# Two of eight one-hots per chunk made on ScalarE in a graph-attention edge phase

## Chip, cores and metric

The kernel runs on one core of a Trainium2 chip. The metric is the device time of one execution in microseconds; the time before is 2601.37 us, the median of three runs (2599.82 to 2601.80).

## What is computed

A layer of a graph network on 6250 nodes of 256 features with 100,000 edges, sorted by target: a four-head attention over the edges, a linear-attention mix and a feed-forward part per node, and then a mixture of eight experts. Only the edge attention is touched by the change:

```python
qi = q[dst]; kj = k[src]; vj = v[src]
alpha = jnp.sum(qi * kj, axis=-1) / jnp.sqrt(jnp.float32(D))
m = jax.ops.segment_max(alpha, dst, num_segments=n)
ex = jnp.exp(alpha - m[dst])
denom = jax.ops.segment_sum(ex, dst, num_segments=n)
out = jax.ops.segment_sum((ex / (denom[dst] + 1e-16))[..., None] * vj, dst, num_segments=n)
```

## The kernel before

Phases follow each other: node projections, tables for the edge steps, the edge phase (some 420 to 1675 us of the span), a dense phase, the experts, and the combination. The edge phase works on 440 steps of 256 edges (two columns of 128 edges on the partitions, so that an edge is a lane of one of two halves `j`). All edges of a step point into one tile of 125 target nodes. Eight steps make a chunk (`SPC`), 55 chunks the phase (`NCH`). Chunks 5 to 49 are run by a hardware loop of nine turns with five chunks each, the rest is written out.

One step takes this way:

- GpSimd gathers the key and value rows of the sources by an indirect DMA, one per half, into a ring `kv` of twenty steps (line 998); a place is free again when ScalarE has weighted it (`weighted`).
- VectorE compares the target rows, laid along the columns, with the partition number: `onehotT` (line 1026), a 125x256 matrix. TensorE multiplies the tile's queries with it: `query_rows` (line 1207), six matmuls into `pq`. VectorE multiplies by the keys (`score_step`, line 1034) and sums over the features of a head (`score_sum`, line 1040).
- When the eight steps of a chunk are scored, a softmax stage takes the running maxima per target by scans, over all engines: TensorE transposes scores and marks (line 1231, 1234), ScalarE copies the marks (`e_marksT`, line 1164), VectorE scans (1062 to 1089) and subtracts (`e_seg`, line 1093), ScalarE takes the exponential (line 1170), TensorE transposes it back.
- ScalarE multiplies the values by the exponentials (`weight`, line 1149: eight instructions of 128x65 per step into `wv`). VectorE makes the second one-hot (`onehot`, line 1018): for both halves at once it compares a row of 0 to 124 (`iota`) with the edge's target row (`st.row`), 128x250 into a ring `oh` of four steps. TensorE sums the weighted values into the tile with it (`sum_step`, line 1218), four matmul records per step, and VectorE adds that to the accumulator `slots` (`add_step`, line 1055).

Each engine runs its own list, in the order in which the code is written. In body `k` of an engine the three chunks `k+1`, `k` and `k-1` are at work: the scores of `k+1`, the softmax stage of `k`, the weights and sums of `k-1`. VectorE's step `s` of a body is: scores of step `s-1` of the next chunk, `onehotT` two steps ahead, `onehot` of step `s` of the chunk behind, the add of its step `s-2`, and then the piece of the softmax stage that belongs to `s` (scans at 2, rows at 3, `e_seg` at 4). ScalarE's step `s` is the weights of step `s` of the chunk behind, with the copies of `e_marksT` behind step 1 and the exponential behind step 5. Engines tell each other by semaphores that count steps or chunks: `sum_step` waits for `weighted` and `onehot`; whoever writes into `oh` waits until the sum four steps earlier is done (`summed`).

Of the kernel before, what the change touches and what calls it, by code (L numbers as in the profile page):

```python
# [21 lines left out]
ACT = mybir.ActivationFunctionType  # L22
# [5 lines left out]
P = 125  # L28
NT = N // P
EP = 128  # L30
# [24 lines left out]
SPC = 8  # L55
# [3 lines left out]
OR = 4  # L59
# [7 lines left out]
RING = 5  # L67
KVR = 20
WR = 4
QP = 3  # L70
PITCH = QP * D // 2
QL = 5
# [4 lines left out]
def ds(start, size):  # L77
    return bass.ds(start, size)


def wait(eng, sem, value):

    if isinstance(value, int) and value <= 0:
        return
    eng.wait_ge(sem, value)  # L85
# [105 lines left out]
def node_phase(nc, c, used, x, w, kv_d, s1_d, qm_d, q_d):  # L191


    with ExitStack() as ctx:
        def sb(name, shape, dt=F32):
            return ctx.enter_context(nc.sbuf_tensor("n_" + name, shape, dt))
# [21 lines left out]
        qr = sb("qr", [P, GU, D])  # L218
        qp = sb("qp", [P, 2 * GU, QP, D], BF16)
        eq = sb("eq", [P, 2, D])  # L220
# [477 lines left out]
def chunk_bodies(eng, body):  # L698


    for c in range(-1, RING):
        body(Chunk(0, c))
    turns = NCH // RING - 1
    with eng.Fori(1, turns) as i:
        for u in range(RING):
            body(Chunk(i, u))
    for c in range(RING * turns, NCH + 2):
        body(Chunk(0, c))
# [198 lines left out]
def edge_phase(nc, c, st, kv_d):  # L907
# [6 lines left out]
    with ExitStack() as ctx:  # L914
        def sb(name, shape, dt=F32):
            return ctx.enter_context(nc.sbuf_tensor("e_" + name, shape, dt))

        def ps(name):
            return ctx.enter_context(nc.psum_tensor("e_" + name, [128, 512], F32))

        def sem(name):
            return ctx.enter_context(nc.semaphore("e_" + name))
# [4 lines left out]
        oh = sb("oh", [EP, OR, 2, P])  # L927
        ohT = sb("ohT", [P, OR, 2, EP], BF16)
        prod = sb("prod", [EP, 2, D])
# [12 lines left out]
        scale = sb("scale", [P, H])  # L942
        wv = sb("wv", [EP, WR, 2, SLOT])
        pq = [ps(f"pq{b}") for b in range(2)]
# [14 lines left out]
        RBO = RB0  # L959

        s_gath = [sem(f"rows_in{r}") for r in range(KVR // 2)]
        names = ("gather_go", "onehot", "onehotT", "query_rows", "prod", "scored",
                 "marks_set", "marks", "scoreT", "marksT", "fwd_own", "ends", "fwd_rows", "carries", "bwd_own",
                 "upto", "sums", "bwd_rows", "segmax", "shifted", "exped", "maxrow", "exT", "ex",
                 "fixarg", "fixexp", "fixrow", "fixcol", "scale", "rescaled", "weighted", "summed", "added", "link", "turn_go")
        S = {n: sem(n) for n in names}
# [39 lines left out]
        def _(dve):  # L1006
# [7 lines left out]

            def onehot(k, s):

                wait(dve, S["summed"], k.c * SPC + s - OR + 1)
                dve.tensor_tensor(oh[:, s % OR, :, :], c.iota[0:EP, 0:P].unsqueeze(1).broadcast_to([EP, 2, P]),  # L1018
                                  st.row[:, ds((k.c * SPC + s) * 2, 2)].unsqueeze(2).broadcast_to([EP, 2, P]),
                                  ALU.is_equal).then_inc(S["onehot"], 1)  # L1020
# [118 lines left out]
        @block.scalar  # L1139
        def _(act):  # L1140
            def weight(k, s):

                q = k.c * SPC + s
                act.wait_ge(S["ex"], k.c + 1)
                wait(act, S["summed"], q - WR + 1)
                w4 = wv[:, k.place(s, WR), :, :].rearrange("p j (h v) -> p j h v", h=H)
                for j in range(2):
                    for h in range(H):
                        m = act.activation(w4[:, j, h, :], kv[:, k.place(s, KVR), j, D + h * VH:D + (h + 1) * VH],  # L1149
                                           ACT.Copy, scale=ex[:, k.ring, h, 2 * s + j:2 * s + j + 1])  # L1150
                m.then_inc(S["weighted"], 1)

            def softmax_stage(k, s):
                if s == 0:
                    wait(act, S["fixarg"], k.c)
                    wait(act, S["scoreT"], k.c)
                    act.activation(marks[:, :, :, 0:T],
                                   st.breaks[:, :, ds(k.c * T, T)].unsqueeze(2).broadcast_to([EP, 2, H, T]),
                                   ACT.Copy).then_inc(S["marks"], 1)
                if s == 1:  # L1160
                    act.wait_ge(S["scoreT"], k.c + 1)
                    wait(act, S["shifted"], k.c)
                    for f in range(2):
                        m = act.activation(marksT[:, f, :], marksP[:, f, :], ACT.Copy,
                                           accum_out=mark_sum[:, f:f + 1])
                    m.then_inc(S["marksT"], 1)

            def softmax_exp(k):
                act.wait_ge(S["shifted"], k.c + 1)
                act.activation(seg[:, :], seg[:, :], ACT.Exp, scale=HD ** -0.5).then_inc(S["exped"], 1)  # L1170

            def softmax_kept(k):
                act.wait_ge(S["exT"], k.c + 1)
                act.activation(ex[:, k.ring, :, :].rearrange("p h t -> p (h t)"), exT, ACT.Copy
                               ).then_inc(S["ex"], 1)
                act.wait_ge(S["fixarg"], k.c + 1)
                wait(act, S["fixcol"], k.c - 1)
                act.activation(fix[:, 2, :], fix[:, 1, :], ACT.Exp, scale=HD ** -0.5).then_inc(S["fixexp"], 1)

            def body(k):  # L1180
                prv = k.plus(-1)
                for s in range(SPC):
                    if prv.step(s):
                        weight(*prv.step(s))
                    if s == 5 and k.within(0, NCH):
                        softmax_exp(k)
                    if s == 7 and k.within(0, NCH):
                        softmax_kept(k)
                    if k.within(0, NCH):
                        softmax_stage(k, s)  # L1190

            act.wait_ge(S["marks_set"], 1)
            chunk_bodies(act, body)

        @block.tensor
        def _(pe):
            def query_rows(k, s, n):

                q = k.c * SPC + s
                if isinstance(q, int) and q in (0, NT // QL):  # L1200

                    pe.wait_ge(st.q_in[0 if q == 0 else 1], 32 if q == 0 else 32 * (QL - 1))
                pe.wait_ge(S["onehotT"], q + 1)
                wait(pe, S["prod"], q - 1)
                for j in range(2):
                    for part in range(QP):
                        m = pe.matmul(pq[s % 2][0:EP, j * D:(j + 1) * D], ohT[:, s % OR, j, :],  # L1207
                                      c.slots[:, ds(n + 1, 1), part * D // 2:(part + 1) * D // 2]
                                      .rearrange("p a d -> p (a d)").bitcast(BF16), start=part == 0, stop=part == QP - 1)
                m.then_inc(S["query_rows"], 1)  # L1210

            def sum_step(k, s):
                q = k.c * SPC + s
                pe.wait_ge(S["weighted"], q + 1)
                pe.wait_ge(S["onehot"], q + 1)
                wait(pe, S["added"], q - 1)
                for j in range(2):
                    m = pe.matmul(pa[s % 2][0:P, 0:SLOT], oh[:, s % OR, j, :], wv[:, k.place(s, WR), j, :],  # L1218
                                  start=j == 0, stop=j == 1)
                m.then_inc(S["summed"], 1)  # L1220
# [43 lines left out]
            def body(k):  # L1264
                nxt, prv = k.plus(1), k.plus(-1)
                for s in range(SPC):
                    if nxt.within(0, NCH):
                        n = pe.value_load(st.tile[0:1, ds(nxt.c * SPC + s, 1)], min_val=0, max_val=NT - 1)
                    if nxt.within(0, NCH):
                        query_rows(nxt, s, n)  # L1270
                    if s == 6 and k.within(0, NCH):
                        exp_back(k)
                    if s == 1 and prv.within(1, NCH):
                        pe.wait_ge(S["fixrow"], prv.c)
                        wait(pe, S["scale"], prv.c - 1)
                        pe.wait_ge(S["onehot"], prv.c * SPC + 1)
                        pe.matmul(growT, oh[0:1, 0, 0, :], fix[:, 2, :], start=True, stop=True
                                  ).then_inc(S["fixcol"], 1)
                    if k.within(0, NCH):
                        softmax_stage(k, s)  # L1280
                    if prv.step(s - 1):
                        sum_step(*prv.step(s - 1))
# [868 lines left out]
def build(nc, w, out):  # L2151
    kv_d = nc.dram_tensor("kv_rows", (N, ROW), F32, kind="Internal").ap()
    s1_d = nc.dram_tensor("skip_rows", (N, D), F32, kind="Internal").ap()
    qm_d = nc.dram_tensor("mixq_rows", (N, D), F32, kind="Internal").ap()
    q_d = nc.dram_tensor("query_parts", (N, QP * D), BF16, kind="Internal").ap()
    with ExitStack() as ctx:
# [34 lines left out]
```

## Time and profile before

| what | value |
|---|---|
| median of three runs | 2601.37 us |
| profiled execution | 2596.55 us |
| its span, first to last instruction | 2594.4 us |
| mean granted TensorE clock | 0.920 |
| HBM read and written | 336.59 MB and 70.71 MB |

The span is what the rows further down measure; the profiled execution's own time is 2.15 us longer. Times in the rows are us from the start of the span unless a column says ns. PE is TensorE, PEld its weight load, DVE VectorE, ACT ScalarE, POOL GpSimd; a q behind an engine's name is its sequencer. "[3.42 <-DVE e_seg L1093]" behind a row says that the engine sat idle for 3.42 us before it, until VectorE's line 1093 was done.

### The profile page before, as it was taken

To read this page: it belongs to the slowest core of one execution; us is meant where nothing else is said; L and a number is where in the kernel's file an instruction comes from. 1 tells how busy PE (TensorE), PEld (TensorE's weight loads), DVE (VectorE), ACT (ScalarE), POOL (GpSimd) and SP (SyncE) were. 2 spreads that over 40 slices of the span, in tenths; PEclk is the share of its full clock that TensorE was granted. 3 is DMA by queue.
4 is the path that set the end of the run, shared out by engine and by line. 5 is a ranking of instruction groups with operands and counts; after the bars stand their busy time and mean duration, and the time that the engine had idled before them with its cause. 6 is when DMAs were issued, how large, how long until landed. Compare 5 with 4: busy or idle time off the path is not lost. (4 is left out here: it accounts for less than half of the span.)

```text
span 2594.4 us, 54008 instructions
## 1 busy us (share of the span) xinstructions
PE 2049.0 (79%) x10080; PEld 1422.6 (55%) x10081; DVE 1986.4 (77%) x6027; ACT 1334.1 (51%) x4876; POOL 1461.9 (56%) x1664
## 2 busy tenths in 40 slices
PE   7999855788787787877878787659999996588880
PEld 3444433455555555555545555448888885366660
DVE  5777433899999999999999999638888886344446
ACT  2333310577777777777777777714444442122220
POOL 3555203777676676766667677126777777244440
PEclk9999976899999999998899999879999998799995
DMA  4555229887777777777777777252222222233339
GB/s 136 158 156 156 79 60 211 234 230 224 208 223 208 208 225 208 222 207 214 217 209 222 211 222 225 62 169 64 70 70 71 62 79 54 75 98 92 100 85 299
DMA packets 229810, 410.08 MB, mean 158 GB/s; under 512 B 55496, under 2 KB 139948, under 8 KB 229600
## 3 DMA queue, kind: packets, MB, share of 16 engines
q0 software_dynamic: 97024, 259.51, 35.7%
q1 hardware_dynamic: 109402, 121.42, 15.5%
q10 hardware_dynamic: 23174, 27.16, 4.0%
q14 instruction: 178, 1.46, 0.2%
q8 instruction: 32, 0.52, 0.1%
HBM read 336.59 MB, written 70.71 MB: 157 GB/s over the span
## 5 line engine op out<-in xcount | busy, mean ns | idle before, releaser
L998 POOL DMA_INDIRECT e_kv<-kv_rows,e_idx x880 | 837.7, 952 | 378.2 <-issue 193.4
L1149 ACT ACTIVATE e_wv<-e_kv,e_ex 128x65 f32<-128x65 f32 x3520 | 864.0, 337 | 22.5 <-issue 22.5
L1218 PE MATMUL e_pa<-e_wv,e_oh 128*125 128x260 f32 x1760 | 517.0, 419 | 42.2 <-DVE slots L1055 28.2
L1207 PE MATMUL e_pq<-slots,e_ohT 125*128 x2640 | 409.6, 292 | 72.4 <-DVE e_ohT L1026 53.9
L1207 PEld LDWEIGHTS e_pq<-slots,e_ohT 125*128 125x128 bf16 x2640 | 245.2, 102 | 258.6 <-issue 193.4
L1218 PEld LDWEIGHTS e_pa<-e_wv,e_oh 128*125 128x125 f32 x1760 | 315.1, 200 | 118.5 <-ACT e_wv L1149 65.2
L1034 DVE TENSOR_TENSOR e_prod<-e_pq,e_kv 128x512 f32<-128x512 f32 x440 | 297.5, 676 | 24.6 <-DMA e_kv<-kv_rows,e_idx 20.6
L1040 DVE TENSOR_REDUCE e_score<-e_prod 128x8 f32<-128x512 f32 x440 | 298.5, 678 | 4.4 <-issue 3.3
L1915 POOL DMA_INDIRECT expert_rows<-m_y,m_dest x108 | 127.5, 1180 | 188.8 <-DVE m_y L1997 181.9
L1055 DVE SCALAR_TENSOR_TENSOR slots<-slots,e_keep,e_pa 125x260 f32 x440 | 209.4, 476 | 14.2 <-PE e_pa L1218 8.3
L1769 PE MATMUL d_pffn<-d_W,d_fT 128*125 128x256 f32 x800 | 186.6, 382 | 0.0
L1018 DVE TENSOR_TENSOR e_oh<-iota,e_row 128x250 f32<-128x250 f32 x440 | 178.2, 405 | 3.0 <-issue 2.2
L1795 PE MATMUL d_ph<-d_hT,d_W 128*128 128x250 f32 x800 | 173.1, 374 | 0.0
L1769 PEld LDWEIGHTS d_pffn<-d_W,d_fT 128*125 128x125 f32 x800 | 147.2, 189 | 20.1
L1795 PEld LDWEIGHTS d_ph<-d_hT,d_W 128*128 128x128 f32 x800 | 142.4, 189 | 27.0
L1450 POOL DMA_INDIRECT token_rows<-d_tok,d_idx x100 | 126.5, 1265 | 28.9 <-issue 25.7
L1026 DVE TENSOR_SCALAR e_ohT<-e_rb,lane 125x256 bf16<-125x256 bf16 x440 | 134.3, 306 | 9.8 <-DMA e_rb<-step_rows 9.8
L1725 ACT ACTIVATE d_fT<-d_ph,d_bf 128x250 f32<-128x250 f32 x200 | 93.8, 469 | 89.4 <-PE d_ph L1795 89.4
L1984 DVE TENSOR_TENSOR m_hid<-m_pu,x_be 125x256 f32<-125x256 f32 x108 | 45.9, 425 | 109.4 <-PE m_pt L2053 44.0
L2031 ACT ACTIVATE m_hid<-m_hid 125x256 f32<-125x256 f32 x108 | 45.0, 417 | 164.3 <-DVE m_hid L1984 164.3
L2062 PE MATMUL m_pu<-x_We,m_tkT 128*125 x432 | 118.5, 397 | 0.5 <-issue 0.5
L1170 ACT ACTIVATE e_seg<-e_seg 68x128 f32<-68x128 f32 x55 | 17.0, 309 | 184.9 <-DVE e_seg L1093 184.9
(289 smaller groups left out, 3429.6 us busy)
## 6 DMA issues: line engine op xcount, KB each, us to landing
e_rb<-step_rows SPq DMA_DIRECT2D x110, 256.0 KB
e_kv<-kv_rows,e_idx POOLq DMA_INDIRECT x880, 3.8
m_tk<-token_rows SPq DMA_DIRECT2D x108, 126.0 KB
kv_rows<-n_kv SPq DMA_DIRECT2D x50, 225.8 KB
f_ya<-expert_rows SPq DMA_DIRECT2D x25, 448.0 KB
query_parts<-n_qp ACTq DMA_DIRECT2D x50, 168.0 KB
slots<-query_parts ACTq DMA_DIRECT2D x5, 1680.0 KB
n_xt<-in_x_dram SPq DMA_DIRECT2D x25, 250.0 KB
```

The source lines that it names most:

```text
L998: pool.indirect_dma_start(out=kv[:, r, j, :], out_offset=None, in_=kv_d[:, :], in_offset=bass.IndirectOffsetOnAxis(ap=idx[:, k.ring, 2 * s ...
L1018: dve.tensor_tensor(oh[:, s % OR, :, :], c.iota[0:EP, 0:P].unsqueeze(1).broadcast_to([EP, 2, P]), st.row[:, ds((k.c * SPC + s) * 2, 2)].un ...
L1026: dve.tensor_scalar(ohT[:, s % OR, :, :], rb[0:P, s // (SPC // 2), s % (SPC // 2), :].rearrange("p (j e) -> p j e", j=2), c.lane[0:P, 0:1] ...
L1034: dve.tensor_tensor(prod[:, :, :], pq[s % 2][0:EP, :].rearrange("p (j d) -> p j d", j=2), kv[:, k.place(s, KVR), :, 0:D], ALU.mult).then_i ...
L1040: dve.tensor_reduce(score[:, k.ring, :, 2 * s:2 * s + 2].rearrange("p h j -> p j h"), prod[:, :, :].rearrange("p j (h d) -> p j h d", h=H) ...
L1055: dve.scalar_tensor_tensor(slot, slot, st.keep[:, ds(q, 1)], pa[s % 2][0:P, 0:SLOT], ALU.mult, ALU.add).then_inc(S["added"], 1)
L1149: m = act.activation(w4[:, j, h, :], kv[:, k.place(s, KVR), j, D + h * VH:D + (h + 1) * VH], ACT.Copy, scale=ex[:, k.ring, h, 2 * s + j:2 ...
L1207: m = pe.matmul(pq[s % 2][0:EP, j * D:(j + 1) * D], ohT[:, s % OR, j, :], c.slots[:, ds(n + 1, 1), part * D // 2:(part + 1) * D // 2] .rea ...
L1218: m = pe.matmul(pa[s % 2][0:P, 0:SLOT], oh[:, s % OR, j, :], wv[:, k.place(s, WR), j, :], start=j == 0, stop=j == 1)
L1769: x = pe.matmul(pffn[0:P, t * D:(t + 1) * D], fT[:, f, t * P:(t + 1) * P], W2[:, f, :], start=f == 0, stop=f == NF - 1)
L1795: x = pe.matmul(ph[f % 2][:, 0:2 * P], W1[:, cc, f * 128:(f + 1) * 128], hT[:, cc, :], start=cc == 0, stop=cc == KC - 1)
L1915: pool.indirect_dma_start(out=xp.y_d[:, :], out_offset=bass.IndirectOffsetOnAxis(ap=dest[:, t.place(TU):t.place(TU) + 1], axis=0), in_=y[: ...
```

## The change

The steps of a chunk are divided: steps 2 and 4 (`BY_ACT`) get their `oh` from ScalarE, the other six from VectorE as before. ScalarE has no comparison, so it takes the absolute difference of `iota` and the target row, one instruction per half with the row as bias (`distance`, 128x125 each), and then the larger of 1 minus that and 0, in place for both halves (`onehot`, 128x250): 1 where they are equal and 0 elsewhere, as the rows are whole numbers. The distances stand ahead of the weights of their step, the clip behind them. Two semaphores are new, `distance` (within ScalarE) and `onehot_act` (from ScalarE to TensorE), and the counts of `onehot` go by six a chunk.

```diff
+BY_ACT = (2, 4)
+BY_DVE = tuple(s for s in range(SPC) if s not in BY_ACT)
...
             def onehot(k, s):
 
+                if s in BY_ACT:
+                    return
                 wait(dve, S["summed"], k.c * SPC + s - OR + 1)
...
+            def distance(k, s):
+
+                wait(act, S["summed"], k.c * SPC + s - OR + 1)
+                for j in range(2):
+                    m = act.activation(oh[:, s % OR, j, :], c.iota[0:EP, 0:P], ACT.Abs, scale=-1.0,
+                                       bias=st.row[:, ds((k.c * SPC + s) * 2 + j, 1)])
+                m.then_inc(S["distance"], 1)
+
+            def onehot(k, s):
+                act.wait_ge(S["distance"], k.c * len(BY_ACT) + BY_ACT.index(s) + 1)
+                act.activation(oh[:, s % OR, :, :], oh[:, s % OR, :, :], ACT.Relu, scale=-1.0, bias=1.0
+                               ).then_inc(S["onehot_act"], 1)
+
...
                 for s in range(SPC):
+                    if prv.step(s) and s in BY_ACT:
+                        distance(*prv.step(s))
                     if prv.step(s):
                         weight(*prv.step(s))
+                    if prv.step(s) and s in BY_ACT:
+                        onehot(*prv.step(s))
...
                 pe.wait_ge(S["weighted"], q + 1)
-                pe.wait_ge(S["onehot"], q + 1)
+                if s in BY_ACT:
+                    pe.wait_ge(S["onehot_act"], k.c * len(BY_ACT) + BY_ACT.index(s) + 1)
+                else:
+                    pe.wait_ge(S["onehot"], k.c * (SPC - len(BY_ACT)) + BY_DVE.index(s) + 1)
                 wait(pe, S["added"], q - 1)
```

ScalarE's list of one chunk in the hardware loop, from the copies of the marks to the exponential, before (`e_wv` x8 are the weights of one step; ISA and REGISTER_ALU are the sequencer's own):

```order
L1164 ACTIVATE e_marksT,e_mark_sum<-e_pS 68x128 x2
L85 REGISTER_ALU
L1149 ACTIVATE e_wv<-e_kv,e_ex 128x65 x16
L85 REGISTER_ALU
L1149 ACTIVATE e_wv<-e_kv,e_ex 128x65 x8
L85 REGISTER_ALU
L1149 ACTIVATE e_wv<-e_kv,e_ex 128x65 x8
L1170 ACTIVATE e_seg<-e_seg 68x128
```

The same piece in the changed kernel, its second half (step 4 and on):

```order
L1180 ACTIVATE e_oh<-iota,e_row 128x125
L1180 ISA
L1180 ACTIVATE e_oh<-iota,e_row 128x125
L1153 ACTIVATE e_wv<-e_kv,e_ex 128x65 x8
L1185 REGISTER_ALU
L1186 ACTIVATE e_oh<-e_oh 128x250
L1153 ACTIVATE e_wv<-e_kv,e_ex 128x65 x8
L1174 ACTIVATE e_seg<-e_seg 68x128
```

Two distances stand ahead of the weights of step 4 and the clip behind them, all ahead of the exponential; step 2 has the same three, behind the copies.

VectorE's list at step 4 of a chunk in the loop, before (`e_tile` is read into a register for the add's address):

```order
L1026 TENSOR_SCALAR e_ohT<-e_rb,lane 125x256
L1123 ISA
L1123 TENSOR_LOAD e_tile
L1123 ISA x2
L1040 TENSOR_REDUCE e_score<-e_prod 128x2x4
L1018 ISA
L1018 TENSOR_TENSOR e_oh<-iota,e_row 128x250
L1055 ISA
L1055 SCALAR_TENSOR_TENSOR slots<-slots,e_keep,e_pa 125x260
L1086 COPY e_carry_in<-e_pS 68x2
```

And in the changed kernel:

```order
L1030 TENSOR_SCALAR e_ohT<-e_rb,lane 125x256
L1127 ISA
L1127 TENSOR_LOAD e_tile
L1127 ISA x2
L1044 TENSOR_REDUCE e_score<-e_prod 128x2x4
L1059 ISA
L1059 SCALAR_TENSOR_TENSOR slots<-slots,e_keep,e_pa 125x260
L1090 COPY e_carry_in<-e_pS 68x2
```

The one-hot and its register instruction are gone, and the add stands right behind the reduction.

## Rows read from the trace of the kernel before

**Rows 1.** The page, busy time, share of the span and instructions of each engine.

```profile
PE 2049.0 (79%) x10080; PEld 1422.6 (55%) x10081; DVE 1986.4 (77%) x6027; ACT 1334.1 (51%) x4876; POOL 1461.9 (56%) x1664
```

**Rows 2.** Windows: length, busy us per engine, granted clock, DMA share, GB/s.

```profile
490.00:1630.00 1140.00, 907.32 (x5017) 608.66 (x5015) 1075.95 (x2841) 869.26 (x3730) 788.08 (x829) 0.94 0.76 217
```

**Rows 3.** Waits from 490 to 1630 us: who for whom, total, times, longest.

```profile
POOL e_kv L998 <- ACT e_wv L1149: 173.4, 246, 3.3
ACT e_seg L1170 <- DVE e_seg L1093: 168.3, 51, 3.5
...
PE e_pS L1244 <- DVE e_bwd L1065: 81.3, 45, 1.9
...
DVE e_fix L1106 <- issue: 28.2, 8, 3.9
...
DVE slots L1050 <- DVE e_scale L1110: 11.2, 52, 0.2
...
DVE e_score L1040 <- issue: 3.0, 9, 0.3
DVE e_prod L1034 <- issue: 0.6, 4, 0.2
```

**Rows 4.** Groups by line: count, busy us, mean ns of one, idle before.

```profile
L1149 ACT ACTIVATE e_wv<-e_kv,e_ex 128x65 f32<-128x65 f32 x3520 | 864.0, 337 | 22.5 <-issue 22.5
L1018 DVE TENSOR_TENSOR e_oh<-iota,e_row 128x250 f32<-128x250 f32 x440 | 178.2, 405 | 3.0 <-issue 2.2
L1157 ACT ACTIVATE e_marks<-e_breaks 128x128 f32 x45 | 13.2, 293 | 0.0
L539 ACT ACTIVATE n_qp<-n_qf 125x256 bf16<-125x256 f32 x50 | 20.4, 408 | 0.0
L1725 ACT ACT_TABLE_LOAD x24 | 30.8, 1283 | 0.4
```

**Rows 5.** Timeline of VectorE, one chunk: start us, us, line, operation.

```profile
1053.92 0.67 DVE L1040 TENSOR_REDUCE e_score<-e_prod 128x8 f32<-128x512 f32 x1
1054.51 0.40 DVE L1018 TENSOR_TENSOR e_oh<-iota,e_row 128x250 f32<-128x250 f32 x1
1054.84 0.14 DVE L1110 TENSOR_SCALAR e_scale<-e_pX 125x4 f32<-125x4 f32 x1
...
1060.95 0.69 DVE L1040 TENSOR_REDUCE e_score<-e_prod 128x8 f32<-128x512 f32 x1
1061.55 0.41 DVE L1018 TENSOR_TENSOR e_oh<-iota,e_row 128x250 f32<-128x250 f32 x1
1061.88 0.48 DVE L1055 SCALAR_TENSOR_TENSOR slots<-slots,e_keep,e_pa 125x260 f32 x1
...
1065.59 0.68 DVE L1034 TENSOR_TENSOR e_prod<-e_pq,e_kv 128x512 f32<-128x512 f32 x1
```

**Rows 6.** Lines 1123 and 1055, VectorE's sequencer: count, duration ns min/median/max.

```profile
L1123 DVEq FUSED_REGOPS  x800: 46/190/210, 478.4 to 1673.4; - x160
L1123 DVEq TENSOR_LOAD <-e_tile x440: 299/305/556, 477.8 to 1673.1; - x147
L1123 DVEq SEQ_ASSERT  x440: 23/23/39, 478.6 to 1673.6; - x147
...
L1055 DVEq FUSED_REGOPS  x386: 57/75/81, 478.9 to 1674.9; - x193
```

**Rows 7.** Timeline of ScalarE: the chunk behind a loop turn, then another.

```profile
797.00 0.31 ACT L1170 ACTIVATE e_seg<-e_seg 68x128 f32<-68x128 f32 x1 [2.69 <-DVE e_seg L1093]
...
1042.00 0.31 ACT L1170 ACTIVATE e_seg<-e_seg 68x128 f32<-68x128 f32 x1 [3.43 <-DVE e_seg L1093]
...
1048.64 0.29 ACT L1157 ACTIVATE e_marks<-e_breaks 128x128 f32 x1
1048.84 2.01 ACT L1149 ACTIVATE e_wv<-e_kv,e_ex 128x65 f32<-128x65 f32 x8
...
1052.36 7.76 ACT L1149 ACTIVATE e_wv<-e_kv,e_ex 128x65 f32<-128x65 f32 x32
1063.54 0.31 ACT L1170 ACTIVATE e_seg<-e_seg 68x128 f32<-68x128 f32 x1 [3.42 <-DVE e_seg L1093]
```

**Rows 8.** Timeline of TensorE in the same chunk.

```profile
1043.49 0.88 PE L1207 MATMUL e_pq<-slots,e_ohT 125*128 x6
...
1057.18 0.22 PE L1244 MATMUL e_pS<-ident,e_mark_sum 68*1 68x68 f32 x1 [1.84 <-DVE e_bwd L1065]
...
1057.41 1.30 PE L1218 MATMUL e_pa<-e_wv,e_oh 128*125 128x260 f32 x4
1058.51 1.49 PE L1207 MATMUL e_pq<-slots,e_ohT 125*128 x6
...
1060.51 2.09 PE L1218 MATMUL e_pa<-e_wv,e_oh 128*125 128x260 f32 x4
1062.40 1.49 PE L1207 MATMUL e_pq<-slots,e_ohT 125*128 x6
```

**Rows 9.** Timeline of ScalarE at the end of the phase.

```profile
1653.85 0.30 ACT L1170 ACTIVATE e_seg<-e_seg 68x128 f32<-68x128 f32 x1
...
1658.13 15.44 ACT L1149 ACTIVATE e_wv<-e_kv,e_ex 128x65 f32<-128x65 f32 x64
```

**Rows 10.** Windows of 2 us, columns as in rows 2.

```profile
1042.00:1044.00 2.00, 1.84 (x10) 1.16 (x11) 2.00 (x5) 2.00 (x9) 1.03 (x2) 1.00 0.70 211
...
1060.00:1062.00 2.00, 1.66 (x6) 1.37 (x7) 2.00 (x6) 0.12 (x1) 1.51 (x2) 0.50 0.75 221
```

More of the change, by code:

```diff
@@ L961, in edge_phase @@
         s_gath = [sem(f"rows_in{r}") for r in range(KVR // 2)]
-        names = ("gather_go", "onehot", "onehotT", "query_rows", "prod", "scored",
+        names = ("gather_go", "onehot", "onehot_act", "distance", "onehotT", "query_rows", "prod", "scored",
                  "marks_set", "marks", "scoreT", "marksT", "fwd_own", "ends", "fwd_rows", "carries", "bwd_own",
@@ L1275, in body @@
                         wait(pe, S["scale"], prv.c - 1)
-                        pe.wait_ge(S["onehot"], prv.c * SPC + 1)
+                        pe.wait_ge(S["onehot"], prv.c * len(BY_DVE) + 1)
                         pe.matmul(growT, oh[0:1, 0, 0, :], fix[:, 2, :], start=True, stop=True
```

## The prediction

> **What bounds the kernel now.** I read the page's busy times first [rows 1]: over the whole span VectorE and TensorE look alike, 77% and 79%, and that is an average over stages which differ. The change touches the edge phase alone, so the windows come next [rows 2]. From 490 to 1630 us VectorE is busy 1075.95 of 1140 us (94%), TensorE 80%, ScalarE 76%, GpSimd 69%. The waits of the same stretch [rows 3] say what the other 6% are: VectorE waits 28.2 us at line 1106 for its own instruction stream (the jump at each loop turn, eight times 3.5 us), 11.2 us for its own result at line 1050, 3.6 us in small pieces, and for no other engine and no DMA at all. Everybody else waits for VectorE: ScalarE 168.3 us at the exponential for `e_seg`, TensorE at its transposes, GpSimd for ScalarE's weights. So here a microsecond taken off VectorE shortens the phase by one, until something else ends later. The profiled execution took 2596.55 us (its span is 2594.4 us), 4.8 us less than the median of 2601.37 us. I make the sum against the profiled run and add the 4.8 us back.
>
> **What goes.** VectorE loses two of the eight one-hots of a chunk, those of steps 2 and 4. The group row says 405 ns each [rows 4], but instructions of VectorE overlap, so what the queue gets back is read from start to start [rows 5]: 1054.51 to 1054.84 at step 2 (followed by the scale) and 1061.55 to 1061.88 at step 4 (followed by the add), 0.33 us each. The reduction ahead keeps its place in the queue, 0.60 us from start to start in both places. So a chunk gives back 0.66 us. There are 55 chunks; those whose one-hots run beside a full body (scores of a later chunk on VectorE) are chunks 0 to 52, 53 of them: 53 x 0.66 = 35 us. Bounds: 53 x 2 x 0.405 = 42.9 us if no overlap returns in its place, and 53 x 2 x 0.27 = 28.6 us if a register instruction of the add, which now stands right behind the reduction, pushes it by the 0.06 us such an instruction takes [rows 6].
>
> **What comes, on ScalarE.** Two instructions of 128x125 with a bias read from memory, and one of 128x250 in place, per moved one-hot. No row of before is just that. The weights (128x65, scale from memory) take 337 ns, and 864.0 us for 3520 of them is one every 245 ns, so 92 ns overlap; copies take 293 ns at 128 columns and 408 ns at 256 [rows 4], 0.9 ns for a column. A distance is nearest to a weight with 60 columns more: 337 + 54 = 391 ns, 0.30 us in the queue. The clip is nearest to the 256-column copy: 0.40 us, 0.31 in the queue. Together 0.91 us. From below, if the bias from memory is free and a distance takes its queue as long as the 128-column copy, 0.20 us from start to start [rows 7]: 0.40 and 0.31, 0.71 us. From above, if nothing overlaps and the clip's bias costs what the weight's scale does (about 0.09 us): 0.78 + 0.49 = 1.27 us. I take 0.91, as every row of such instructions in a series overlaps: 1.8 us a chunk (1.4 to 2.5). The added wait of the clip on the second distance stands behind eight weights (some 2 us), so it is over when it is reached; the wait ahead of the distance is the one that the weights of the same step have anyway.
>
> **What hides it.** Both additions lie between the copies of `e_marksT` and the exponential, and there ScalarE has a hole [rows 7]: it starts the weights of steps 2 to 5 at 1052.36, ends them at 1060.12 and then stands 3.42 us until VectorE has `e_seg`. After the change VectorE is there 0.66 us sooner, so 2.76 us are left, and 1.8 us (2.5 at most) go in: the exponential is still released by VectorE. The chunk behind a loop turn has a hole of 2.69 us, 2.03 then: 0.2 us to spare, and 0.5 us late at the upper bound, in eight turns 4 us, which I put in the range only. Behind the distance and the clip on ScalarE stand the weights of steps 2 to 5, later by 0.6 to 1.8 us, and TensorE's sums wait for those and for the clip. At step 2 marks and copies end at 1052.36; two distances, eight weights and the clip end some 2.9 us later, near 1055.3, and TensorE takes that sum at 1057.41, behind a wait of 1.84 us for VectorE's scan [rows 8]. The sums of steps 3 to 5 have more room. GpSimd refills a row of the gather ring when its weight is done. The ring is twenty steps deep and the scores run fifteen steps ahead of the weights by the code, so five steps, over 10 us, lie between such a gather and its use; 1.8 us of that can be spared, and VectorE waited for no gather in the stretch [rows 3].
>
> **Where it isn't hidden.** In the last two bodies VectorE has no more scores to make and ScalarE is the slow one: the exponential of the last chunk at 1653.85 has no idle time ahead of it, and the last 64 weights run in one piece from 1658.13 for 15.44 us [rows 9]. There chunks 53 and 54 pay in full: 2 x 1.8 = 3.6 us (2.8 to 5.1), and what VectorE saves there is worth nothing. No work of the next phase starts before that end, so all of it moves by the net amount.
>
> **Sum.** -34.6 (53 x 2 x 0.327) + 3.6 = -31.0 us: 2596.55 - 31.0 = 2565.5 us, and 2570 us beside the median. Its own range is -42.9 + 2.8 = -40 to -28.6 + 5.1 + 4 = -19.5, that is 2561 to 2582 us.
>
> **A rule against it.** On VectorE the one-hot is one instruction of 405 ns, on ScalarE three of together 0.9 us by the rows above. The Trainium skill, in "ScalarE: Activation LUTs", section "Rules for kernel authors", says to use VectorE and not ScalarE for simple functions such as relu, as it is up to three times as fast per element. As the rows bear out the ratio, were ScalarE's time what counts, the sum would be 110 x (0.91 - 0.33) = +64 us, about 2665 us. I go by the holes of [rows 7], where ScalarE waits for VectorE, and keep the rule's outcome in the second rival.
>
> **The rivals.** First, **the gain is cut at TensorE**. Its lead over VectorE is finite, and in some stretches it runs at 1.2 GHz, the lower of its two clocks (granted clock 0.50 from 1060 to 1062, 1.00 from 1042 to 1044 [rows 10]): there the query rows take 1.49 us for 0.88 and the sums up to 2.09 us for 1.11 [rows 8]. The query rows begun at 1062.40 are ready near 1063.9, VectorE takes them at 1065.59 [rows 5]: 1.7 us of lead in the worst stretch, of which the change takes up to 0.66 us. That speaks against it; for it speaks that a longer stretch at the lower clock would use up the rest. If one of the two steps gains nothing for that reason: -17.3 + 3.6 = -13.7 us, 2588 us. Chance 0.12.
>
> Second, on the other side, **ScalarE becomes the bound**. It is busy 869.26 us in the 52 chunks from 490 to 1630 [rows 2], 16.7 us a chunk, and a chunk away from the loop turns takes 21.5 us (the exponentials at 1042.00 and 1063.54 [rows 7]). Up to 4.8 us a chunk, 2.4 us for one moved one-hot, it only fills its idle time; each 0.1 us more for a one-hot costs 53 x 0.2 = 10.6 us. A table load of 1.28 us [rows 4] ahead of the distances and another for the way back would make 3.47 us of each: 53 x 2.14 = 113 us and 14 us at the tail, some 2728 us. The new order has no such load in the phase, which speaks against it; at 2.7 us, by some cost that no row shows, it would be 32 + 11 = +43 us, 2644 us. Chance 0.07.
>
> Third, **VectorE's sequencer, not its datapath, sets the step**, so that taking an instruction out gives nothing: ahead of each reduction it reads a register from memory (305 ns) and works on it (190 and 23 ns) [rows 6]. For a step that makes some 0.8 us with the others, against 2.1 us of datapath, and only 3.0 us of waits for issue stand at the reduction [rows 3]; I hold it unlikely. It would leave +3.6 us, 2605 us, within what a measurement of this kernel can tell from no change (0.2%, some 5 us). That the work doesn't move at all can be left out: the new order has the two one-hots on the other engine. Chance 0.07.
>
> **How the numbers follow.** Forecast 0.74, TensorE 0.12, sequencer 0.07, ScalarE 0.07. Faster by over 0.2%: 0.74 + 0.12 = 0.86; within 0.2%: 0.07; slower: 0.07. The range is that of the forecast, taken on to the first rival: 2560 to 2590 us.
>
> **What the profile after should show.** VectorE still without a wait for another engine in the edge phase, its busy share near 94%; a chunk away from the loop turns at 20.8 us instead of 21.5; the hole ahead of the exponential at about 0.9 us, still ended by VectorE; distances of about 0.39 and clips of about 0.40 us; ScalarE's busy time up by about 100 us. Wrong I would be if VectorE shows waits for TensorE at lines of the scores or the adds, if the hole ahead of the exponential is gone and the chunk is as long as before, or if the reduction is followed by idle time for issue.

## The result: 44.6 us faster, where 31 were forecast

The changed kernel took 2556.04 us (median of four runs, 2552.74 to 2558.00) where the kernel before took 2600.60 us (2594.75 to 2601.80): a ratio of 0.9835, 95% interval 0.9821 to 0.9849. The forecast was 2570 us in a range of 2560 to 2590; the time lies below it. The profiled execution's span went from 2594.4 to 2550.6 us, 43.8 us less, where the sum had said 31.0.

The page after, the line that answers to [rows 1]:

```profile
PE 2037.4 (80%) x10080; PEld 1407.7 (55%) x10081; DVE 1943.9 (76%) x5917; ACT 1431.0 (56%) x5206; POOL 1470.7 (58%) x1664
```

ScalarE is busy 96.9 us longer (1431.0 against 1334.1; "about 100" was said). The groups by line of the new instructions, beside the weights, with count, busy us and mean ns:

```profile
L1153 ACT ACTIVATE e_wv<-e_kv,e_ex 128x65 f32<-128x65 f32 x3520 | 880.6, 337 | 25.6 <-PE e_pa L1242 13.7 <-issue 11.9
...
L1180 ACT ACTIVATE e_oh<-iota,e_row 128x125 f32<-128x125 f32 x220 | 74.8, 391 | 0.0
L1186 ACT ACTIVATE e_oh<-e_oh 128x250 f32<-128x250 f32 x110 | 44.3, 402 | 0.0
```

The distances took 391 ns and the clips 402 ns: the two sizes estimated from the nearest rows were met. The timeline of ScalarE in one chunk, answering to [rows 7]:

```profile
995.31 0.31 ACT L1174 ACTIVATE e_seg<-e_seg 68x128 f32<-68x128 f32 x1 [0.66 <-DVE e_seg L1097]
...
1005.95 0.68 ACT L1180 ACTIVATE e_oh<-iota,e_row 128x125 f32<-128x125 f32 x2
1006.53 2.02 ACT L1153 ACTIVATE e_wv<-e_kv,e_ex 128x65 f32<-128x65 f32 x8
1008.45 0.40 ACT L1186 ACTIVATE e_oh<-e_oh 128x250 f32<-128x250 f32 x1
1008.75 2.02 ACT L1153 ACTIVATE e_wv<-e_kv,e_ex 128x65 f32<-128x65 f32 x8
1010.66 0.68 ACT L1180 ACTIVATE e_oh<-iota,e_row 128x125 f32<-128x125 f32 x2
1011.24 2.02 ACT L1153 ACTIVATE e_wv<-e_kv,e_ex 128x65 f32<-128x65 f32 x8
1013.16 0.40 ACT L1186 ACTIVATE e_oh<-e_oh 128x250 f32<-128x250 f32 x1
1013.46 2.02 ACT L1153 ACTIVATE e_wv<-e_kv,e_ex 128x65 f32<-128x65 f32 x8
1016.24 0.31 ACT L1174 ACTIVATE e_seg<-e_seg 68x128 f32<-68x128 f32 x1 [0.77 <-DVE e_seg L1097]
1036.88 0.31 ACT L1174 ACTIVATE e_seg<-e_seg 68x128 f32<-68x128 f32 x1 [0.77 <-DVE e_seg L1097]
```

The two distances together take the queue 0.58 us (1005.95 to 1006.53), the clip 0.30 us: 0.88 us for the 0.91 that was estimated. The hole ahead of the exponential is 0.77 us, still ended by VectorE, and the exponentials stand 20.64 and 20.93 us apart. The waits of the edge phase, from 490 to 1590 us, answering to [rows 3] (who for whom, total us, times, longest):

```profile
ACT e_seg L1174 <- DVE e_seg L1097: 42.9, 52, 1.2
...
DVE e_fix L1110 <- issue: 20.4, 8, 3.0
...
DVE slots L1054 <- DVE e_scale L1114: 11.2, 52, 0.2
...
DVE e_score L1044 <- issue: 3.0, 9, 0.4
DVE e_prod L1038 <- issue: 1.5, 9, 0.2
```

VectorE waits for no other engine here, as was said. But one line isn't as before: at the loop turn, where it waits for its own instruction stream, 28.2 us have become 20.4. VectorE's timeline at step 4 of a chunk, answering to [rows 5], has the add right behind the reduction, 0.60 us from start to start:

```profile
1076.11 0.68 DVE L1044 TENSOR_REDUCE e_score<-e_prod 128x8 f32<-128x512 f32 x1
1076.71 0.47 DVE L1059 SCALAR_TENSOR_TENSOR slots<-slots,e_keep,e_pa 125x260 f32 x1
```

Cut by the starts of VectorE's subtraction `e_seg` (once in each of 55 chunks), the 43.8 us lie here. "Away from turns" are the 42 chunks between the third and the 53rd start without a loop turn, "with a turn" the eight others:

| stretch | before | after | difference | forecast |
|---|---|---|---|---|
| 42 chunks away from turns, mean us | 21.416 | 20.703 | -29.9 | -27.5 |
| 8 chunks with a turn, mean us | 25.70 | 23.79 | -15.3 | -5.2 |
| first two chunks and the one from the 53rd start to the 54th | 64.26 | 62.73 | -1.5 | -2.0 |
| the rest, from the 54th start to the last add | 39.36 | 42.74 | +3.4 | +3.6 |
| ahead of the first subtraction, and behind the edge phase | 1385.7 | 1385.3 | -0.4 | 0 |

(The middle columns of the first two rows are means of one chunk; the differences are of all.) The sum missed by 12.8 us, and ten of it stand in the second row: 1.26 us in each of the eight chunks with a turn that the one-hots don't explain.

### The profile page after: what moved, and what is told of

The parts are those of the page before. It is cut to its first block and busy times, and to the rows that moved or that the text cites. A ratio compares the mean times of both kernels' runs of the same rounds, so it can differ in the third digit from the quotient of the medians.

```text
span 2550.6 us, 54831 instructions
## 1 busy us (share of the span) xinstructions
PE 2037.4 (80%) x10080; PEld 1407.7 (55%) x10081; DVE 1943.9 (76%) x5917; ACT 1431.0 (56%) x5206; POOL 1470.7 (58%) x1664
## 5 line engine op out<-in xcount | busy, mean ns | idle before, releaser
L1000 POOL DMA_INDIRECT e_kv<-kv_rows,e_idx x880 | 846.4, 962 | 322.3 <-issue 232.7
L1153 ACT ACTIVATE e_wv<-e_kv,e_ex 128x65 f32<-128x65 f32 x3520 | 880.6, 337 | 25.6 <-PE e_pa L1242 13.7
L1242 PE MATMUL e_pa<-e_wv,e_oh 128*125 128x260 f32 x1760 | 497.7, 407 | 49.4 <-DVE slots L1059 25.4
L1228 PE MATMUL e_pq<-slots,e_ohT 125*128 x2640 | 400.0, 285 | 60.3 <-DVE e_ohT L1030 51.6
L1242 PEld LDWEIGHTS e_pa<-e_wv,e_oh 128*125 128x125 f32 x1760 | 304.5, 193 | 127.8 <-issue 32.7
L1228 PEld LDWEIGHTS e_pq<-slots,e_ohT 125*128 125x128 bf16 x2640 | 236.8, 100 | 247.5 <-issue 186.1
L1059 DVE SCALAR_TENSOR_TENSOR slots<-slots,e_keep,e_pa 125x260 f32 x440 | 209.2, 476 | 18.7 <-PE e_pa L1242 12.8
L1022 DVE TENSOR_TENSOR e_oh<-iota,e_row 128x250 f32<-128x250 f32 x330 | 134.0, 406 | 2.7 <-issue 2.6
L1030 DVE TENSOR_SCALAR e_ohT<-e_rb,lane 125x256 bf16<-125x256 bf16 x440 | 125.5, 286 | 7.6 <-DMA e_rb<-step_rows 7.6
L2086 PE MATMUL m_py<-x_We,m_hidT 128*125 x432 | 111.9, 381 | 0.0
```

What stands on the lines that cost most here:

```text
L1000: pool.indirect_dma_start(out=kv[:, r, j, :], out_offset=None, in_=kv_d[:, :], in_offset=bass.IndirectOffsetOnAxis(ap=idx[:, k.ring, 2 * s ...
L1059: dve.scalar_tensor_tensor(slot, slot, st.keep[:, ds(q, 1)], pa[s % 2][0:P, 0:SLOT], ALU.mult, ALU.add).then_inc(S["added"], 1)
L2086: x = pe.matmul(out, lhsT[:, cc, :], weights[:, ds(e, 1), cc, :].rearrange("p a d -> p (a d)"), start=cc == 0, stop=cc == KC - 1)
```

## Experiments: whose turn, and why it is shorter

Two theories were put to the test: a **stream** theory (VectorE's own instruction list, by its length or by its place in memory, sets the time of the turn) and a **traffic** theory (ScalarE's moved work changes what the others do at the turn). The measure is the gap on VectorE's queue at the loop's branch. The queue's rows of one turn show it, before (count, duration ns, first start):

```profile
L704 DVEq COMPARE_BRANCH  x1: 62/62/62, 1000.7 to 1000.7; - x1
...
L704 DVEq FUSED_REGOPS  x1: 51/51/51, 1005.5 to 1005.5; - x1
```

and after:

```profile
L706 DVEq COMPARE_BRANCH  x1: 63/63/63, 1084.2 to 1084.2; - x1
...
L706 DVEq FUSED_REGOPS  x1: 51/51/51, 1087.4 to 1087.4; - x1
```

The branch is done at 1000.8, and the next instruction of the same queue runs at 1005.5: 4.7 us in which nothing is issued. After, it is 3.1 us. Over the eight turns the mean is 4.26 us before (3.9 to 4.7) and 3.27 us after (3.1 to 3.7). (All such means are taken from starts printed to 0.1 us and are good to some 0.1 us.)

The datapath shows the same, and one thing more. VectorE's timeline at this turn, before:

```profile
1000.27 0.69 DVE L1040 TENSOR_REDUCE e_score<-e_prod 128x8 f32<-128x512 f32 x1 [0.34 <-issue]
1000.87 0.41 DVE L1018 TENSOR_TENSOR e_oh<-iota,e_row 128x250 f32<-128x250 f32 x1
1001.20 0.48 DVE L1055 SCALAR_TENSOR_TENSOR slots<-slots,e_keep,e_pa 125x260 f32 x1
1005.56 0.16 DVE L1106 TENSOR_SCALAR e_fix<-e_fix 1x4 f32<-1x4 f32 x1 [3.88 <-issue]
```

and after, with a reduction of the chunk behind it:

```profile
1083.76 0.69 DVE L1044 TENSOR_REDUCE e_score<-e_prod 128x8 f32<-128x512 f32 x1
1084.36 0.41 DVE L1022 TENSOR_TENSOR e_oh<-iota,e_row 128x250 f32<-128x250 f32 x1
1084.69 0.48 DVE L1059 SCALAR_TENSOR_TENSOR slots<-slots,e_keep,e_pa 125x260 f32 x1
1087.46 0.16 DVE L1110 TENSOR_SCALAR e_fix<-e_fix 1x4 f32<-1x4 f32 x1 [2.29 <-issue]
...
1102.89 0.69 DVE L1044 TENSOR_REDUCE e_score<-e_prod 128x8 f32<-128x512 f32 x1 [0.33 <-issue]
```

Start by start, the mean chunk with a turn lost 1.91 us: 0.65 for the two one-hots, 0.98 at the branch, and 0.35 just ahead of it, where the hole before the reduction is gone (the rest, 0.07 us, goes the other way). That hole is not saved: it stands ahead of another reduction of the loop now, and the waits have the same nine of 3.0 us in all before and after (`e_score <- issue`). So what the turns gave to the whole is what they gave at the branch, 8 x 0.98 = 7.8 us.

**VectorE's part alone (e1_dve_part).** The one-hots of steps 2 and 4 go from VectorE, and ScalarE makes none; TensorE's sums of those steps use an older one-hot, so the result is not that of the layer. GpSimd sets `oh` to zero once at its start.

```diff
                 for s in range(SPC):
-                    if prv.step(s) and s in BY_ACT:
-                        distance(*prv.step(s))
                     if prv.step(s):
                         weight(*prv.step(s))
-                    if prv.step(s) and s in BY_ACT:
-                        onehot(*prv.step(s))
...
-                if s in BY_ACT:
-                    pe.wait_ge(S["onehot_act"], k.c * len(BY_ACT) + BY_ACT.index(s) + 1)
-                else:
+                if s not in BY_ACT:
```

> VectorE's part alone: its one-hots of steps 2 and 4 are left out and nobody makes them, so TensorE sums those two steps of a chunk with an older one-hot. ScalarE's list is that of the kernel before, VectorE's that of the changed one. Stream theory (the loop turn got shorter because VectorE's own instruction list is shorter or lies elsewhere in memory): the gap on VectorE's queue from the loop's branch to the next instruction is 3.2 to 3.4 us as in the changed kernel (4.3 before), a chunk away from the turns takes 20.7 us, and the whole is 3.4 us shorter than the changed kernel, as ScalarE's tail is back at its old length: 2552 us. Traffic theory (ScalarE's moved work changed what the other engines and the DMAs do at the turn): the gap is back at 4.3 us, 2560 us.

Measured in one execution: 2544.77 us beside 2599.05. Gap 3.19 us, chunks away from turns 20.69 us, with a turn 23.60, the stretch from the 53rd subtraction to the last add 59.6 us (63.2 after, 60.3 before). The short turn comes without any of ScalarE's work: the traffic theory falls here. It also prices ScalarE's part in the changed kernel: nothing in the chunks away from turns (20.69 beside 20.70 us), 0.2 us in each of the eight with a turn, 3.5 us in the tail.

**ScalarE's part alone (e2_act_part).** VectorE makes all eight; ScalarE makes its two besides, into a tile `spare` that nobody reads.

```diff
                 for s in range(SPC):
+                    if prv.step(s) and s in BY_ACT:
+                        distance(*prv.step(s))
                     if prv.step(s):
                         weight(*prv.step(s))
+                    if prv.step(s) and s in BY_ACT:
+                        onehot(*prv.step(s))
```

> ScalarE's part alone: VectorE makes all eight one-hots as before, ScalarE makes two more per chunk into a tile that nobody reads. Both theories of the prediction's sum: distances of 0.39 us and clips of 0.40 us, a chunk away from the turns stays at 21.4 us, the hole ahead of the exponential shrinks from 3.42 to about 1.6 us, the tail is 3.4 us longer: 2604 us. Stream theory: VectorE's gap at the branch stays at 4.3 us. Traffic theory: it falls to 3.3 us, and the whole comes to 2596 us.

Measured in one execution: 2594.91 us beside 2599.05, where 2604 was expected for an unchanged turn and 2596 by the traffic theory. The total can't decide, as the kernel before took from 2590.69 to 2603.15 us in the executions of this study; the stretches of the profile can. Gap 4.00 us, 0.26 less than before but far from the 3.27 after; hole 1.50 us, tail 63.6 us as expected. Chunks away from turns took 21.25 us, not 21.42. The groups by line show where 0.1 of those 0.16 us come from, a copy of four numbers inside the softmax stage, here

```profile
L1077 DVE COPY e_rows<-e_rows 1x4 f32<-1x4 f32 x54 | 11.1, 206 | 1.8
```

and before

```profile
L1075 DVE COPY e_rows<-e_rows 1x4 f32<-1x4 f32 x54 | 16.5, 306 | 1.9
```

That copy is shorter by 100 ns on average (its median before is 362 ns, after the change 158), and the time from the start of the scan behind it to that of the next scan falls from 0.31 to 0.21 us. ScalarE's added work itself isn't the cause, as the copy is as short in e1_dve_part, which has none of it:

```profile
L1080 DVE COPY e_rows<-e_rows 1x4 f32<-1x4 f32 x54 | 8.8, 162 | 1.9
```

It may go with how the lists of the two engines stand to each other in time; with what the copy overlaps isn't shown.

**By place or by length.** Two runs give VectorE's list back its old place or length. The first puts eight fills ahead of the edge phase (e3_head_back), the second a comparison of two columns where the one-hot was (e4_tiny):

```diff
             cnt = Count(dve, S["link"])
+            for a in range(8):
+                dve.memset(pad[:, a % 64:a % 64 + 1], 0.0)
```

```diff
                 if s in BY_ACT:
+                    dve.tensor_tensor(tiny[:, BY_ACT.index(s), :, :], c.iota[0:EP, 0:1].unsqueeze(1).broadcast_to([EP, 2, 1]),
+                                      st.row[:, ds((k.c * SPC + s) * 2, 2)].unsqueeze(2), ALU.is_equal)
                     return
```

> The changed kernel with eight one-element fills ahead of VectorE's edge phase, so that the loop's first instruction is as many instructions from the start of VectorE's list as in the kernel before; the loop itself keeps the changed length. If the place of the loop's head in memory sets the time of the turn: VectorE's gap at the branch is back at 4.3 us and the whole is 8 us longer, 2564 us. If the loop's length or what stands in it sets it: the gap stays at 3.3 us, 2556 us.

> The changed kernel with a comparison of 128x2 in the place of each removed one-hot on VectorE (nobody reads it), so that VectorE's list has the length of before inside the loop and ahead of it, and the register instructions of before too. Stream theory, by place or by length: the gap at the branch is back at 4.3 us. Traffic theory: it stays at 3.3 us. A chunk away from the turns is longer than the changed kernel's 20.70 us by what two such instructions take, some 0.1 to 0.2 us, so 2566 to 2572 us by the stream theory and 2558 to 2564 by the other.

Measured: 2564.41 us with a gap of 3.36 us, and 2571.20 us with a gap of 4.02 us. So the place of the loop's first instruction doesn't do it, while a loop of the old length, almost without the work, brings the old gap back. The total of e3_head_back rose by 8 us all the same, and for other reasons: chunks away from turns took 20.79 us, and the untouched stretch behind the edge phase 926.6 us where it had taken 921.5. I had expected that sum for the wrong cause.

Length and the place of the loop's *end* were still one thing in these two. 24 and 72 fills ahead of the changed kernel part them:

```diff
+            for a in range(24):
+                dve.memset(pad[:, a % 64:a % 64 + 1], 0.0)
```

> The changed kernel with 24 one-element fills ahead of VectorE's edge phase: the loop's last instruction is now as far from the start of VectorE's list as in the run with tiny comparisons (and two short of the kernel before), the loop itself has the changed length. If the place of the loop's end in memory sets the gap at the branch: 4.0 us, and a turn chunk of 25.0 us. If the loop's length sets it: 3.3 us and 23.8 to 24.0 us. A chunk away from the turns: 20.7 to 20.8 us, as the small holes in VectorE's stream fall on other instructions.

> The same with 72 fills, which puts the loop's head and end at a third place. Length theory: the gap at the branch stays at 3.3 us, as in the changed kernel and with 8 and 24 fills. Place theory: another value than with 8 and 24, somewhere from 3 to 5 us.

Measured: 2568.36 us and a gap of 4.16 us with 24 fills; 2554.42 us and 3.39 us with 72. The loop had the changed length in both. So at one length it is the place that moves the gap. The last test takes the kernel before, long loop and all eight one-hots, and moves only the place, by 46 fills:

```diff
+            for a in range(46):
+                dve.memset(pad[:, a:a + 1], 0.0)
```

> The kernel before with 46 one-element fills ahead of VectorE's edge phase, nothing else: its loop now ends where that of the run with 72 fills ended (gap at the branch 3.4 us there), with the long loop of before. Place theory: the gap falls from 4.3 to 3.4 us and a turn chunk from 25.7 to 24.6 us or so, without any part of the change; some 2592 us. If the place tells nothing for this loop: 4.0 to 4.3 us and 25.6 us, 2599 us.

> The kernel before with the 46 fills once more, timed in five rounds. If the place of VectorE's loop is worth what the turns showed (eight of 1.4 us): 2599 - 11 = 2588 us, a ratio of 0.9957 whose interval excludes 1, the gap at the branch near 3.2 us and turn chunks near 24.3 us again. If the one look before was a lucky execution: 2597 to 2600 us, with the gap back near 4.3 us.

Measured: 2582.89 us in a first execution; later, in eight, 2588.48 us (2584.73 to 2590.54) beside 2597.69, a ratio of 0.9963, interval 0.9951 to 0.9976. Gap 3.17 and 3.16 us, chunks with a turn 24.29 and 24.31 us (25.70 before), chunks away from turns 21.41 us as before. The wait at the loop turn, one row of the waits from each run, first the kernel before with 46 fills:

```profile
DVE e_fix L1109 <- issue: 19.6, 8, 2.9
```

then e5_pad24 and e4_tiny:

```profile
DVE e_fix L1113 <- issue: 30.2, 8, 4.1
```

```profile
DVE e_fix L1113 <- issue: 26.4, 8, 3.6
```

All runs by the place of the loop's end, counted in instructions of VectorE's built list that do more than wait:

| run | loop's end | loop's length | mean gap us |
|---|---|---|---|
| before / e2_act_part | 1388 | 624 | 4.26 / 4.00 |
| e4_tiny | 1386 | 622 | 4.02 |
| e5_pad24 | 1386 | 606 | 4.16 |
| e9_before_pad46 / e12_before_placed | 1434 | 624 | 3.17 / 3.16 |
| e6_pad72 | 1434 | 606 | 3.39 |
| e3_head_back | 1370 | 606 | 3.36 |
| after / e1_dve_part / e7_tail_on_dve | 1362 | 606 | 3.27 / 3.19 / 3.36 |
| e10_three_placed (below) | 1362 | 598 | 3.61 |
| e8_three (below) | 1350 | 598 | 3.79 |
| e11_four (below) | 1338 | 589 | 3.69 |

At the same end, loops of 606 and 622 or 624 instructions agree within 0.3 us; at the same length, another end moves the gap by 0.9 us. The shorter loops of the last three rows fit less well: at 1362 the one of 598 has 0.3 us more than those of 606. How the place acts (what is read ahead, in what pieces) no run here shows.

These runs also tell what the change is worth when the loop ends at the same place without and with it, to two instructions. From the first subtraction to the last add, in us, one profiled execution each:

| loop's end without and with the change | without | with | difference |
|---|---|---|---|
| 1388 and 1386 (before, e5_pad24) | 1208.7 | 1174.2 | -34.5 |
| 1434 and 1434 (e12_before_placed, e6_pad72) | 1196.9 | 1161.2 | -35.7 |
| 1388 and 1362 (before, after) | 1208.7 | 1165.3 | -43.4 |

So the one-hots' move is worth some 35 us at either place, and the other 8 us of the measured pair are the place.

**The tail.** Chunks 53 and 54 get all their one-hots from VectorE again (e7_tail_on_dve):

```diff
+def by_act(k, s):
+    return s in BY_ACT and not (isinstance(k.c, int) and k.c >= TAIL)
...
-                if s in BY_ACT:
+                if by_act(k, s):
                     return
```

> The changed kernel, but chunks 53 and 54, whose one-hots run when ScalarE is the slow engine, get all eight from VectorE again. By the prediction's term for the tail: the stretch from the scores' end to the last add is 3.4 us shorter than in the changed kernel and as long as before (60 us from the subtraction of chunk 52 to the last add, 63.2 in the changed kernel), all else as there: 2552.6 us. Rival: VectorE's adds and sums set the tail and it stays at 63 us, 2556 us.

Measured: from the 53rd subtraction to the last add 60.2 us (63.2 after), so the term for the tail is borne out. The whole took 2558.80 us (2555.47 to 2562.34; ratio to before 0.9849, interval 0.9833 to 0.9865), not 2552.6: the stretch behind the edge phase took 927.2 us in the profiled execution, 921.5 in the changed kernel's. It was between 919 and 928 us in all profiles of this study, though none touches its work, and 921.7 and 924.9 us in two executions of one and the same kernel. TensorE's mean granted clock in it was 0.911 in the shortest and 0.902 in the longest, but 0.903 in both the 921.5 and the 927.2 us. What moves it stays open. So the tail's 3 us are shown in their stretch and not in the total.

**More steps, and the best version.** `BY_ACT = (2, 4, 6)` (e8_three), then `(2, 4, 6, 7)` (e11_four):

```diff
-BY_ACT = (2, 4)
+BY_ACT = (2, 4, 6)
```

> Steps 2, 4 and 6 on ScalarE. VectorE gives back another 0.33 us per chunk; ScalarE gets 0.91 us more, and this time behind the exponential, where it stands 1.0 us ahead of the copies of the marks. By holes: a chunk away from the turns takes 20.4 us, 52 x 0.33 = 17 us less, the tail 1.7 us more: 2541 us. By the rival of the prediction (ScalarE becomes the bound): its busy time of 19.5 us a chunk leaves only 0.9 us, waits of VectorE or TensorE for the weights or one-hots appear, and the chunk stays at 20.6 us or more: 2553 us or later.

> Steps 2, 4, 6 and 7 on ScalarE: 3.64 us of its time per chunk are then one-hots, 20.3 us with the rest, while VectorE would need about 20.0 us. The second rival's point is passed: ScalarE is last, VectorE and TensorE show waits for the weights or one-hots, the hole ahead of the exponential is gone in most chunks, a chunk away from the turns takes 20.3 us or more, not shorter than with three steps, and the tail is 1.8 us longer: 2541 to 2560 us. If holes were all that counts and ScalarE's waits went away with its load: 20.0 us a chunk, 2526 us.

Measured with three: 2541.32 us (2538.42 to 2542.52), ratio 0.9774, interval 0.9758 to 0.9790; chunks away from turns 20.32 us. The total is the one expected, though not in every part: the gap at the branch rose to 3.79 us, so that a chunk with a turn took 23.96 us, 0.16 more than with two steps, and the chunks away from turns gave 0.38 us instead of 0.33. With four: 2547.64 us (2545.16 to 2550.68), ratio 0.9803, interval 0.9786 to 0.9819; chunks away from turns 20.36 us, 0.4 us longer than VectorE's list asks for (20.32 - 0.33), and the tail from the 53rd subtraction on 68.3 us (65.5 with three). The window of 500 to 1570 us of the run with four, columns as in [rows 2]:

```profile
500.00:1570.00 1070.00, 867.49 (x4965) 576.42 (x4962) 1003.21 (x2613) 1033.38 (x4303) 791.00 (x821) 0.98 0.80 229
```

ScalarE is now the busiest (97%, VectorE 94%), and the wait for the subtraction is down to

```profile
ACT e_seg L1174 <- DVE e_seg L1097: 12.0, 29, 0.8
```

The waits for weights or one-hots that I had expected did not show: VectorE waited 0.8 us for ScalarE in this window and TensorE's weight load 1.3 us. That ScalarE takes over between three and four one-hots a chunk is read from its busy share, from the hole and from the chunk that got no shorter, not from a wait of the others. Three steps with the tail on VectorE and the loop's end at the place of the changed kernel's (e10_three_placed, the edits of e7_tail_on_dve and 12 fills):

> Steps 2, 4 and 6 on ScalarE in chunks 0 to 52, all on VectorE in chunks 53 and 54, and 12 one-element fills ahead of VectorE's edge phase, so that the loop ends where that of the changed kernel ends. Place theory and tail term together: the gap at the branch is 3.3 us (3.8 in the run with three steps), the tail from chunk 52 on some 60 us (65.5 there), chunks away from the turns 20.3 us: 2541 - 5 - 4 = 2532 us. If the tail's gain is lost again behind the edge phase: 2537 us.

Measured: 2543.07 us (2536.42 to 2545.43), ratio 0.9777, interval 0.9757 to 0.9797, no better than three steps alone. The tail came down to 59.4 us, but the gap only to 3.61 us (3.79 with three), chunks away from turns took 20.44 us and the stretch behind the edge phase 927.4 us. So with three steps the same place in the list didn't give the same gap; the place as counted here isn't the whole cause. The fastest median of all versions is that of three steps on ScalarE, 2541.32 us.

## Why the prediction was wrong, step by step

- **What bounds the kernel**: right. VectorE waited for no other engine before or after in the loop, and each step taken off it shortened the chunk, up to three steps.
- **What goes**, 0.33 us from start to start: right in size. Away from turns a chunk lost 0.71 us for 0.66 forecast, and the two one-hots are 0.65 of it. The other 0.06 us is what two things leave that the prediction didn't have: 0.13 us less for other work of VectorE (most of it at the copy of four numbers in e2_act_part), and 0.07 us more for the hole that came over from the chunks with a turn. That they nearly cancel is luck.
- **What comes**, 0.91 us on ScalarE: 0.88. **What hides it**: right, hole 0.77 where 0.94 follows from the sum. **Where it isn't hidden**: +3.4 us for +3.6, and e7_tail_on_dve took it away by the means named.
- **The sum**: this step failed. It took 53 chunks alike. Eight of them hold a loop turn, and the 28.2 us of [rows 3] at line 1106 were read as a fixed price of the turn, without a reason given. They became 20.4: the term that was put at nothing measured 8 x 0.98 = 7.8 us. The runs put it on the place of the loop in VectorE's list: the kernel before gains 9 to 11 us by 46 fills and nothing else, and with the loop's end at one place (to two instructions) the change is worth 34.5 and 35.7 us in the edge phase, where the sum had 31.0 and the measured pair shows 43.4. The change took eight instructions off VectorE ahead of the loop and 18 in it, and so moved the loop's end from 1388 to 1362. Most of the miss, some 8 of 12.8 us, then, is no effect of what the change does but of where it left the code; the other 4 to 5 us are in the main the work of VectorE that became shorter (under "What goes"), which no term had. The row that showed the wait as "issue" should have gone into the range in both directions. How the place acts stays open, and with three steps the place counted here didn't tell the gap.
- **A rule against it**: a moved one-hot took 0.88 us of ScalarE's queue for the 0.33 us that VectorE got back, and the kernel was faster all the same, as ScalarE's time was idle time. With four steps hardly any of it was. The ratio of 2.7 is one of three instructions against one, in float32. The Trainium skill, "ScalarE: Activation LUTs", section "Rules for kernel authors", gives its "up to about 3× faster" per element in bf16. So the rows bore out a like number, and not the page's ratio.
- **The rivals**: VectorE showed no wait for TensorE (the 1.11 us of a sum at the higher clock stands at 1042.36 of TensorE's timeline, not in [rows 8]); the sequencer set neither step, as the reduction was followed by the add 0.60 us after its start; ScalarE became the busiest engine at e11_four, with 3.5 us of one-hots a chunk, and the fourth gave nothing. The prediction's 4.8 us was the room in a chunk of 21.5 us; in one of 20.0 us, which VectorE then asks for, it is 3.3 us (20.0 - 16.7).

## What to carry to other kernels

Where one engine sets the pace and another waits for it in every round, work may go to the waiting one at nearly three times its price, up to the size of the hole; read that hole from one round of the timeline and not from busy shares, and look at the rounds at the end, in which the other engine is last and the work costs its full price (3.4 us here). Before a change is credited with its gain, look at the rows that wait for "issue" at loop turns: code of another length moves them, here by 8 us of 44. A few one-element fills ahead of the loop, put on both kernels so that their loops end at the same place, tell that part from the change's own.

## What the runs showed that was not expected

- The stall of VectorE at a loop's branch is 3.2 to 4.3 us and goes with where the loop lies in its list; TensorE's queue shows 0.06 to 0.12 us at the same branch and ScalarE's some 3 us (means of 2.7 to 3.4). Within the loop, too, holes of 0.2 to 0.3 us ahead of single instructions changed their place when eight fills moved the list.
- With more work on ScalarE, and none less of its own, VectorE's chunk was 0.16 us shorter (e2_act_part).
- The stretch behind the edge phase varies by up to 9 us between profiles of kernels that are alike there.
